# A two-block network on eight cores: the order of the first stage's loads and stores, and one store DMA per half tile

**Profile.** How to read it: one execution, slowest core, us unless ns; L and a number is a source line. 1 busy time by engine, 2 the same in 40 slices (tenths; PEclk the granted TensorE clock), 3 DMA queues, 4 the chain that set the end, 5 groups by cost and what they waited for, 6 DMA issues and landing times. The chain is left out here.

```text
span 928.5 us, 14266 instructions; the slowest of 8 cores (904.4 to 928.5 us)
## 1 busy us (share of the span) xinstructions
PE 666.3 (72%) x5310; PEld 524.0 (56%) x5310; DVE 563.0 (61%) x754; ACT 513.4 (55%) x1089; POOL 324.0 (35%) x305
## 2 busy tenths in 40 slices
PE   0893599990992496784671675079608999999997
PEld 0892488870872253221330575058507888888886
DVE  1524255564992068899999983189723555555554
ACT  0464156551551267788787887255324656556563
POOL 5131000000000057789898630530032444435352
PEclk9996699995897597897786788579958999999999
DMA  6876764433365914014000007676569800000000
GB/s 140 227 205 158 230 178 147 159 98 104 132 183 149 182 29 79 1 37 85 0 1 0 1 0 168 187 197 208 175 168 180 172 16 31 16 30 16 31 16 30
DMA packets 63056, 96.66 MB, mean 104 GB/s; under 512 B 10186, under 2 KB 46267, under 8 KB 62939
## 3 DMA queue, kind: packets, MB, share of 16 engines
q1 hardware_dynamic: 59078, 91.79, 37.8%
q0 software_dynamic: 1248, 3.65, 1.5%
q10 hardware_dynamic: 2661, 0.31, 0.4%
HBM read 60.51 MB, written 35.22 MB: 103 GB/s over the span
## 5 line engine op out<-in xcount | busy, mean ns | idle before, releaser
L1918 POOL TENSOR_TENSOR hidden_part<-hidden_whole,hidden_part 128x448 fp32r<-128x448 f32 x84 | 94.0, 1157 | 144.3 <-ACT hidden_part L1897 144.3
L256 PE MATMUL omni_ps<-conv_windows,conv_bands 114*56 114x112 f32 x1536 | 83.2, 266 | 32.7 <-DVE conv_windows L1024 30.9
L256 PEld LDWEIGHTS omni_ps<-conv_windows,conv_bands 114*56 114x56 f32 x1536 | 76.3, 133 | 42.4 <-issue 30.5
L1807 PE MATMUL f_out_ps<-hidden_part,ffn_wv_parts 128*128 128x448 f32 (+1 forms) x420 | 92.0, 374 | 0.7 <-POOL hidden_part L1918 0.7
L1807 PEld LDWEIGHTS f_out_ps<-hidden_part,ffn_wv_parts 128*128 128x128 f32 (+1 forms) x420 | 73.3, 180 | 14.5 <-POOL hidden_part L1918 5.5
L256 PE MATMUL dw_ps<-conv_windows,conv_bands 116*56 116x112 f32 (+1 forms) x1536 | 79.0, 261 | 0.0
L256 PEld LDWEIGHTS dw_ps<-conv_windows,conv_bands 116*56 116x56 f32 x1536 | 73.7, 131 | 9.0 <-ACT conv_out L833 7.3
L1953 DVE TENSOR_SCALAR hidden_whole<-f_hid_ps 128x448 f32<-128x448 f32 x84 | 52.2, 622 | 32.2 <-POOL hidden_part L1918 20.7
L1079 ACT ACTIVATE conv_out<-omni_ps 120x224 f32<-120x224 f32 x96 | 28.4, 388 | 70.1 <-PE omni_ps L256 28.6
L1353 PE MATMUL proj_ps<-mixT_ends,kvr_weights_ends 128*128 128x448 f32 x126 | 64.6, 597 | 0.0
L1351 PE MATMUL proj_ps<-mixT_low,kvr_weights_low 128*128 128x448 f32 x84 | 43.7, 604 | 27.4 <-ACT k_all L1415 26.6
(11 more groups left out here) (206 smaller groups left out, 1619.1 us busy)
## 6 DMA issues: line engine op xcount, KB each, us to landing
conv_windows<-x_pointwise SPq DMA_DIRECT2D x48, 208.0 KB
conv_windows<-y_gelu SPq DMA_DIRECT2D x28, 288.0 KB
conv_windows<-tok SPq DMA_DIRECT2D x24, 288.0 KB
x_pointwise<-conv_windows SPq DMA_DIRECT2D x8, 672.0 KB
y_gelu<-conv_out SPq DMA_DIRECT2D x48, 112.0 KB
att_mix<-conv_out SPq DMA_DIRECT2D x48, 112.0 KB
ffn_mix<-conv_out SPq DMA_DIRECT2D x48, 112.0 KB
ffn_tok<-tok SPq DMA_DIRECT2D x8, 672.0 KB
```

Source lines behind the costliest of these rows:

```text
L256: mm = pe.matmul(bank[half * HALF:half * HALF + TP, :, :, lo:hi], bands[0:ROWS[k], at:at + TP], windows[0:ROWS[k], :, half * SETS + q // S ...
L1807: return pe.matmul(bank, rounded(w), rounded(x), start=start, stop=stop)
L1918: pool.tensor_tensor(rounded(kk[n % 2][1][:, h, :]), whole[h % KW], kk[n % 2][0][:, h, :], ALU.subtract).then_inc(kl_ready, 1)
```

**Timings so far.**

| what | value |
|---|---|
| time, median of 3 runs | 928.07 us (924.31 to 928.87) |
| the profiled execution's own time | 930.33 us |
| span of its slowest core, core 1 | 928.5 us (other cores 904.4 to 926.8) |
| busy: PE, PE weight load | 666.3 us (72%), 524.0 us (56%) |
| busy: DVE, ACT, POOL | 563.0 us, 513.4 us, 324.0 us |
| mean granted TensorE clock, core 1 | 0.869 |
| 0 to 68 us: PE busy, DMA engines busy | 41.89 us, 0.77 of the stretch |
| 68 to 130 us: PE busy, DMA engines busy | 36.70 us, 0.70 |
| 130 to 250 us: PE busy, DMA engines busy | 94.91 us, 0.40 |

**Computes.**

```python
# x: (16, 192, 56, 56), float32 throughout
y    = einsum('bchw,oc->bohw', x, pw_w)                       # 1x1 convolution
x_pw = bn(y, pw_g, pw_b, pw_m, pw_v) + x                      # scale = g / sqrt(v + 1e-5)
out  = bn(dwconv13x13(x_pw), dwk_*) + bn(x_pw * dw1_w, dw1_*)
x    = gelu(out)

tok  = tokens(x)                                              # (16, 3136, 192)
mix  = omni(layernorm(tok), att_*)     # a0*x + a1*dw1x1(x) + a2*dw3x3(x) + a3*dw5x5(x)
k, v = mix @ att_wk.T, mix @ att_wv.T
r    = sigmoid(mix @ att_wr.T)
v    = wkv(wkv(k, v along rows) along columns)                # decayed, running softmax sums
tok  = tok + gamma1 * ((r * v) @ att_wo.T)
mix  = omni(layernorm(tok), ffn_*)
kk   = square(relu(mix @ ffn_wk.T))                           # 768 wide
tok  = tok + gamma2 * (sigmoid(mix @ ffn_wr.T) * (kk @ ffn_wv.T))
```

**Modification.** In prepare, the norm vectors of the 1x1 convolution are loaded to one partition instead of 97; the scale is worked out there, and TensorE spreads it to 97 partitions by a product with a row of ones into PSUM. The 1x1 weights and the identity are loaded from ScalarE's queue. The first image's x comes in three parts (3, 4 and 7 of 14 blocks), the second's in one, behind the constants of the 13x13 taps. The second image's store is split: channels 0 to 79 are stored in prepare, and the windows of group 0 are loaded there; channels 80 to 191 are stored at the start of the depthwise stage, ahead of the other groups' windows. The bias row, the fold matrix, the cleared output tiles and the wait for the zeroed margins are moved from one stage to the other, and the store of the feed-forward taps goes behind the window loads. An exponential of ScalarE moves from prepare to attention.

In all three stages with output tiles, a half tile is stored by one DMA of 56 partitions. The last group's second half is issued by ScalarE. The sums of the depthwise stage are stored by one DMA instead of four.

```diff
-def store_tiles(eng, plane, tile, first, signal):
+def store_tiles(eng, plane, tile, first, signal, halves=range(2)):

     sets = tile.shape[2]
-    for half in range(2):
-        for o in range(TR):
-            at = half * HALF + o
-            eng.dma_start(dram(plane.t, plane.at(0, o, 0, first + half * sets * SET),
-                               [[plane.col, TW], [TW * plane.col, NT], [1, sets * plane.set]]),
-                          tile[at:at + TR * (TW - 1) + 1:TR].rearrange("p s h b c i -> p s (h b c i)")
-                          ).then_inc(signal, 16)
+    for half in halves:
+        eng.dma_start(dram(plane.t, plane.at(0, 0, 0, first + half * sets * SET),
+                           [[plane.row, TP], [TW * plane.col, NT], [1, sets * plane.set]]),
+                      tile[half * HALF:half * HALF + TP].rearrange("p s h b c i -> p s (h b c i)")
+                      ).then_inc(signal, 16)
...
+class Handover:
+
+
+    SPLIT = 2 * GC + SET
+
...
+
+        X_PARTS = [(0, 3), (3, 7), (7, PJ // 2)], [(0, PJ // 2)]
+        x_loaded = [[m.sem(f"x_loaded{b}_{part}") for part in range(len(X_PARTS[b]))] for b in range(B)]
...
             vecs = ins["vecs"]
-            for dst, src in ((bcv[:, 0, :], dram(vecs, V["pw_v"] * C, [[0, CT + 1], [1, C]])),
-                             (bcv[:, 3, :], dram(vecs, V["pw_g"] * C, [[0, CT + 1], [1, C]])),
-                             (bcv[CT:CT + 1, 6:10:3, :], dram(vecs, V["pw_b"] * C, [[0, 1], [3 * C, 2], [1, C]])),
-                             (wpw[0:CT], by_part(ins["pw_wt"])), (keep.ident[:, :], ins["ident"])):
-                sp.dma_start(dst, src).then_inc(pw_loaded, 16)
+            sp.dma_start(bcv[0:1, 0:4:3, :], dram(vecs, V["pw_v"] * C, [[0, 1], [3 * C, 2], [1, C]])).then_inc(row_loaded, 16)
+            sp.dma_start(bcv[CT:CT + 1, 6:10:3, :], dram(vecs, V["pw_b"] * C, [[0, 1], [3 * C, 2], [1, C]])
+                         ).then_inc(pw_loaded, 16)
             for b in range(B):
-                for part in range(2):
-                    at = part * (HW // 2)
-                    sp.dma_start(xin[b][0:CT].rearrange("p (k n) -> p k n", k=KT)[:, :, at:at + HW // 2],
-                                 dram(ins["x"], b * C * HW + at, [[HW, CT], [CT * HW, KT], [1, HW // 2]])
+                if b:
+                    sp.wait_ge(taps13_loaded, 16 * 3)
+                for part, (lo, hi) in enumerate(X_PARTS[b]):
+                    at, size = 2 * PXC * lo, 2 * PXC * (hi - lo)
+                    sp.dma_start(xin[b][0:CT].rearrange("p (k n) -> p k n", k=KT)[:, :, at:at + size],
+                                 dram(ins["x"], b * C * HW + at, [[HW, CT], [CT * HW, KT], [1, size]])
                                  ).then_inc(x_loaded[b][part], 16)
             for n, name in enumerate(("select13", "select5")):
...
+            sp.dma_start(over.fold[:, :], ins["fold"]).then_inc(bias_moved, 16)
+            sp.wait_ge(tables_ready, 3)
+            sp.dma_start(bias_d, sd[0:1, 1, :]).then_inc(bias_moved, 16)
+            sp.wait_ge(bias_moved, 2 * 16)
+            for half in range(2):
+                sp.dma_start(over.bias[half * HALF:min((half + 1) * HALF, OUTP)],
+                             dram(bias_d, half * QH, [[0, (HALF, TP)[half]], [GC, GROUPS], [1, QH]])
+                             ).then_inc(bias_moved, 16)
+
             sp.wait_ge(written, MARGINS)
-            for b in range(B):
-                sp.wait_ge(ps_free, (b + 1) * BLOCKS)
-                store_pairs(sp, xpw, b, xp[b], 0, C, xpw_stored)
-            sp.wait_ge(rest_taken, len(batches))
-            sp.dma_start(taps_d, ffn_taps[:, :]).then_inc(stored, 16)
-            sp.wait_ge(bias_ready, 1)
-            sp.dma_start(bias_d, sd[0:1, 1, :]).then_inc(stored, 16)
-            sp.wait_ge(xpw_stored, PAIRS * B)
-            sp.wait_ge(stored, 2 * 16)
+            sp.wait_ge(ps_free, BLOCKS)
+            store_pairs(sp, xpw, 0, xp[0], 0, C, xpw_stored)
+            sp.wait_ge(ps_free, B * BLOCKS)
+            store_pairs(sp, xpw, 1, xp[1][:, :, 0:over.SPLIT], 0, over.SPLIT, first_stored)
+            sp.wait_ge(zeros_stored, 48 * len(planes))
+            sp.wait_ge(xpw_stored, PAIRS)
+            sp.wait_ge(first_stored, PAIRS)
+            load_windows(sp, tiles.windows[Tiles.SPARE], xpw, K13, 0, GC, over.loaded)
+            sp.wait_ge(bias_moved, 4 * 16)

...
-            pe.wait_ge(pw_loaded, 16 * 5)
+            pe.wait_ge(row_ready, 2)
+            pe.matmul(gain_ps, ones[:, :], sc[0:1, 0, :], start=True, stop=True).then_inc(gain_ready, 1)
             pe.wait_ge(weights_ready, KT + 1)
             pe.wait_ge(written, ONES)
             for b in range(B):
                 for i in range(BLOCKS):
-                    if i % (BLOCKS // 2) == 0:
-                        pe.wait_ge(x_loaded[b][i // (BLOCKS // 2)], 16)
+                    for part, (lo, hi) in enumerate(X_PARTS[b]):
+                        if i == lo:
+                            pe.wait_ge(x_loaded[b][part], 16)
                     n = b * BLOCKS + i
                     if n >= NB:
...
-            dve.wait_ge(pw_loaded, 16 * 5)
-            dve.tensor_scalar_add(sd[:, 0, :], sd[:, 0, :], BN_EPS).then_inc(var_ready, 1)
+            dve.memset(ones[:, :], 1.0).then_inc(row_ready, 1)
+            dve.wait_ge(row_loaded, 16)
+            dve.tensor_scalar_add(sd[0:1, 0, :], sd[0:1, 0, :], BN_EPS).then_inc(var_ready, 1)
+            dve.wait_ge(root, 1)
+            link(dve.reciprocal(sd[0:1, 0, :], sd[0:1, 0, :]))
+            dve.tensor_mul(sc[0:1, 0, :], sc[0:1, 0, :], sd[0:1, 0, :]).then_inc(row_ready, 1)
             dve.wait_ge(taps13_loaded, 16 * 3)
             dve.tensor_scalar_add(cd[:, :, :], colv[:, :, 0:3], BN_EPS).then_inc(var_ready, 1)
             dve.tensor_scalar_add(sd[0:1, 1:3, :], sd[0:1, 1:3, :], BN_EPS).then_inc(var_ready, 1)
-            dve.wait_ge(root, 1)
-            link(dve.reciprocal(sd[:, 0, :], sd[:, 0, :]))
-            link(dve.tensor_mul(sc[:, 0, :], sc[:, 0, :], sd[:, 0, :]))
+            dve.wait_ge(pw_loaded, 16 * 3)
+            dve.wait_ge(gain_ready, 1)
             for k in range(KT):
-                dve.tensor_mul(wpw[0:CT, k, :], wpw[0:CT, k, :], sc[0:CT, 0, :]).then_inc(step, 1)
-            dve.tensor_mul(sh[CT:CT + 1, 0, :], sh[CT:CT + 1, 0, :], sc[CT:CT + 1, 0, :]).then_inc(step, 1)
...

+            for dst, src in ((wpw[0:CT], by_part(ins["pw_wt"])), (keep.ident[:, :], ins["ident"])):
+                act.dma_start(dst, src).then_inc(pw_loaded, 16)
             for dst, src in ((colv[:, :, :], ins["vec_cols"]), (dwk[:, :, :], by_part(ins["dwk_w"])),
                              (free(bcv[0:1, 1:2, :], [[3 * C, 4], [1, 2 * C]]),
                               dram(ins["vecs"], V["dwk_v"] * C, [[0, 1], [3 * C, 4], [1, 2 * C]]))):
                 act.dma_start(dst, src).then_inc(taps13_loaded, 16)
+            act.wait_ge(var_ready, 1)
+            act.activation(sd[0:1, 0, :], sd[0:1, 0, :], ACT.Sqrt).then_inc(root, 1)
             for dst, src in ((alph[:, :], dram(ins["alphas"], 0, [[0, CT], [1, 8]])),
                              (w5[:, 0], by_part(ins["att_w5"])), (w5[:, 1], by_part(ins["ffn_w5"])),
                              (w3[:, 0], by_part(ins["att_w3"])), (w3[:, 1], by_part(ins["ffn_w3"])),
                              (w1[:, 0], ins["att_w1"]), (w1[:, 1], ins["ffn_w1"])):
                 act.dma_start(dst, src).then_inc(taps5_loaded, 16)
-            act.wait_ge(var_ready, 1)
-            act.activation(sd[:, 0, :], sd[:, 0, :], ACT.Sqrt).then_inc(root, 1)
...
         @block.sync
         def _(sp):
-            for g in range(WINDOWS):
+            split = Handover.SPLIT
+            store_pairs(sp, src, B - 1, over.last_image[:, :, split:C], split, C - split, over.rest_stored)
+            for g in range(1, WINDOWS):
+                if g == 2:
+                    sp.wait_ge(over.rest_stored, PAIRS)
                 load_windows(sp, win[g], src, K13, g * GC, GC, loaded[g])
+            sp.dma_start(taps_d, over.ffn_taps[:, :]).then_inc(over.taps_stored, 16)
             for g in range(GROUPS):
...
-                store_tiles(sp, dst, out[g % OUTS], g * GC, stored[g % OUTS])
-            sp.wait_ge(copied, 1)
-            for o in range(TR):
-                sp.dma_start(dram(sums_dst.t, sums_dst.at(0, o),
-                                  [[sums_dst.col, TW], [TW * sums_dst.col, NT], [1, B * 2 * SL]]),
-                             both[o:o + TR * (TW - 1) + 1:TR, :, :]).then_inc(sums_stored, 16)
-            sp.wait_ge(sums_stored, TR * 16)
+                store_tiles(sp, dst, out[g % OUTS], g * GC, stored[g % OUTS], range(2 if g < GROUPS - 1 else 1))
+            sp.wait_ge(reduced, 2 + B + 1 + 1)
+            sp.dma_start(dram(sums_dst.t, sums_dst.at(0, 0), [[sums_dst.row, TP], [TW * sums_dst.col, NT], [1, B * 2 * SL]]),
+                         both[:, :, :]).then_inc(sums_stored, 16)
+            sp.wait_ge(sums_stored, 16)
```

(120 more changed lines are left out.)

23 lines of the change are left out of this document (4 added, 19 removed).

**Predicted.** The prediction took a line of handovers, not one engine's work, to bound the kernel where the change acts: 928 - 24 (up to and into depthwise) - 12 (store issues at stage ends) = 892 us, range 876 to 908.

**Outcome.** Run time went down by 3.9%.

The changed kernel takes 891.64 us in the median of 4 runs (888.69 to 907.69), the kernel before 927.98 us (924.31 to 928.87, 4 runs). The ratio is 0.9611, with a 95% interval of 0.9585 to 0.9637; the run of 907.69 was disturbed and is not in it. The forecast was 892 us.

What follows compares the result with a forecast made beforehand.

Steps and rivals of the forecast that it cites:

- In the middle of a stage they are hidden: Output tile stores, eight issues (6.3 us) a tile: cost only at the ends of depthwise and both mixing stages, 4 each, -12.
- TensorE's start: First stage: weights ready and TensorE beginning at about 13 to 14 us, 12 earlier; second image's store then starts near 57.
- The split store: Before depthwise: only 80 of 192 channels land before group 0's window loads, 8.7 of 20.8 us; windows land near 78.
- I allow 2 us of new wait: Depthwise stage: rest of the store and group 1's windows have group 0's 17 us to land; 2 us wait makes -26 -24.
- The way to the other side: One large store lands later than four small; ScalarE waits 4 us more per later group, 48 us, 940 total; slower 0.03.

**Why the total was right and several of its parts were not.**

The main cause of the 36 us is the issue time of SyncE. Each output tile went out in eight DMAs of 0.78 us of issuing each, and in the two mixing stages SyncE issued without a gap and set their pace. With the eight DMAs put back into the changed kernel it took 912.74 us instead of 891.64: 21 us. The rest, about 14 (the ratio to before is then 0.9852), is what the other parts of the change give together. On the slowest cores of the two profiles the first stage up to the depthwise one is 15.3 us shorter, the depthwise stage 7.4 longer, and the way from it to the first 5x5 product 4.7 shorter. These parts were not timed one by one.

**"In the middle of a stage they are hidden": this step failed.** The prediction counted a tile's issues at the ends of the stages only, 4 us for each of three. At the end of depthwise the number came, 27.3 to 22.7 us from the last depthwise to the first 5x5 product in the mean of the cores, but hardly from the eight issues: with eight small DMAs again and the last half still on ScalarE it was 23.3. What remains there is the second queue and the one DMA for the sums, which no run separates. In the middle of the depthwise stage the issues were hidden: it took 100.0 us before, and with the eight DMAs back 106.5 against the changed kernel's 105.1. In the mixing stages they were on the path for every group: before, 6.7 us of stores and 2 to 3 us of loads for each group followed each other without a pause from 248 to 310 us. There the gain was 11.3 and 11.1 us in the mean and not 4. The prediction had the 6.3 us for a tile, but did not set them, with the loads, against the 9 to 10 us that a group took there. That it is the issuing and not the shape of the transfers is shown by the eight small DMAs with four of them moved to ScalarE: 895.78 us, and 69.5 us for the first mixing stretch, which is 77.5 with nearly all on SyncE. The Trainium skill, in "DMA: Bandwidth & Descriptors", section "Issuing engines are not separate DMA queues", says that issuing from several engines saves only the sequencer's time, which it calls usually small relative to the DMA. The runs agree on what is saved: the pieces were the same, and only their issuing moved. For the kernel that time was worth 17 us, because SyncE's queue set the pace; how it compares with the transfers' own time no run here shows.

**TensorE's start was right, what follows from it was not.** It began at 14.2 us on the slowest core (13 to 14 forecast). But the 25.6 us of before belonged to the latest of eight cores; their mean was 20.5. And the second image's store, forecast near 57, started at 57.9 to 59.1 us on only six cores. On the other two, which set the time, it started at 70.7 and 71.2, later than the 69.6 of before. The new order asks for the second image's x while the 5x5 taps' constants are still on their way; on those two cores VectorE got the constants at 31 and 34 us instead of 18 to 23, took the 13x13 taps late, and TensorE stood still for 10.4 to 10.5 us. With that x held back until the constants had landed, no core waited more than 0.52 us there and the kernel took 885.37 us. So the start gained 11 us on the slowest core and gave all of it back.

**The split store worked, but its terms were sized otherwise, and it has a price.** The forecast for the way from the last 1x1 product to the first depthwise one was 14 us less; it was 15.3 less in the mean (36.1 to 20.8), on those two cores and the others alike. The prediction reckoned each channel of the store at 20.8/192 us. With 176 channels ahead of the loads instead of 80 the way took 28.8 us, so 96 channels are worth 8.0 us and not 10.4. At that rate, as an estimate, the 112 channels held back give 9.3 of the 15.3 us; what loading the first windows alone and before the stage ends adds was not tried separately. With 176 channels the depthwise stage behind took 100.0 us and not 105.1, so 5.1 of the 8.0 us come back as the wait of the next paragraph.

**"I allow 2 us of new wait" was too little, for another reason.** The windows came in time. What came late was group 0's output store: SyncE, still busy with 24 window loads when the first group was done, issued it behind eight more, and ScalarE, which needs the buffer again, waited 3.3 to 5.5 us. Before, too, the store stood behind all these loads, but depthwise began later against them: the store went out 23.7 us after the first depthwise product on the slowest core, in the changed kernel 31.0. The stage grew by 5.1 us in the mean, by 7.4 on the slowest core. With the store issued ahead of the last eight loads it went out 24.0 us after that product, the wait was gone and the stage took 100.3 us, as before the change; the kernel's time stayed at 892.15 us.

**The way to the other side did not happen.** A large DMA that lands late was to cost ScalarE 4 us in each of the later groups. In the mixing stages its waits on the stores fell from 19.6 to 5.6 and from 21.9 to 11.4 us on the slowest cores; in depthwise one wait is new, but it stays with small DMAs (4.0 to 8.2 us) and goes when the order of the issues is changed.

So 892 against 891.64 is luck, a sum of errors that cancel: on the slowest core the first stage gave 11 us less than forecast and the depthwise stage 5 more of a wait, the mixing stages gave 19 more than forecast, and attention and feed-forward, forecast unchanged, took 2 us longer.

**What to carry to other kernels.**

Read the queue that issues the DMAs like any other engine: where its issues follow each other without a gap, they can set the pace in the middle of a stage as well, and fewer DMAs or a second issuing engine pay there. They pay only until the next limit takes over: here some 5.4 us of issuing was saved for each of six tiles, 32 us in a mixing stage, and the stage gained 11. When a load is moved ahead, look for what else is in flight at that moment and which engine stands, in program order, in front of a later arrival; and judge an early start by the slowest core's next handover, not by the start. When a stage begins earlier, ask what the queue still has to issue ahead of that stage's own stores. A forecast for a stage that all cores run should rest on the rows of several cores, since the slowest one changes.

**What the runs showed of the hardware.**

A DMA of 56 partitions (448 KB as the profile counts it) takes less issue time than one of 14 (112 KB): 0.44 to 0.48 us in the median against 0.78. Why is open; the two also differ in the step between partitions, and no run takes that apart.

One small load on ScalarE's queue can land far behind its neighbours beside a large one on SyncE's. On core 7 of the changed kernel the six loads of the 5x5 constants land 12.1 us after their issue in the median, and the last of them, issued at 8.6 us, after 25.6; the second image's x, 2352 KB, is issued at 11.5. On how many of the eight cores this happens changes from run to run: two, seven, six, four and seven, and none when the large load waits. Why it meets some cores and not others is open.

The granted clock can be lower behind a short pause. Windows of the changed kernel, core 7, around ScalarE's wait in the depthwise stage (length, busy time and instructions of PE, PEld, DVE, ACT and POOL, then granted clock, DMA share, GB/s):

```profile
118.00:127.00 9.00, 9.00 (x151) 7.84 (x153) 5.14 (x7) 5.55 (x14) 0.00 (x0) 1.00 0.86 288
127.00:134.00 7.00, 2.88 (x55) 2.65 (x50) 2.45 (x3) 1.46 (x4) 0.00 (x0) 0.90 0.86 301
134.00:141.00 7.00, 7.00 (x70) 5.97 (x70) 1.38 (x2) 2.28 (x9) 0.00 (x0) 0.61 0.58 200
141.00:149.00 8.00, 8.00 (x135) 6.92 (x134) 4.25 (x5) 4.59 (x13) 0.00 (x0) 1.00 0.02 6
```

TensorE stood still for 4.1 us; the granted clock was 1.00 ahead of that and 0.61 in the 7 us behind it, most of them at the lower level of 1.2 GHz, in which 70 products ran instead of some 117 (at 151 in 9 us). A wait of 4.1 us thus cost this core about 7: the set of products that ends it starts 8.5 us after the set ahead (125.12 to 133.60 us), 4.2 more than the usual 4.3, and the next set 7.0 us later instead of 4.1. It is not always so: on core 2 the same wait held TensorE for 3.3 us, and the granted clock of the 6.6 us behind it is 1.00.
